# ScalarE issues the write of the turned gate weights to DRAM; covered waits are dropped, the gate rows are cleared late

## The diff under test

The write of the turned weights leaves SyncE's list (lead 2.8502) and enters ScalarE's (lead 0.3), where it is issued on ScalarE's own DMA queue. Experts 0 and 1 change places in the lists of TensorE and ScalarE. Waits that another wait or the order of a list covers are left out, among them those of `gates_to_all` for the products four chunks back; `y_made` counts pairs of experts. The clearing of the rows in `gates` moves to just ahead of GpSimd's main list.

```diff
-PE_ORDER = {"router": 5.3253, "expert0": -0.8039, "expert1": -0.1947, "expert2": -0.9119, "expert3": -1.0701,
+PE_ORDER = {"router": 5.3253, "expert0": -0.1947, "expert1": -0.8039, "expert2": -0.9119, "expert3": -1.0701,
             "output0": -2.9084, "output1": -3.1104, "conv": 7.8794}
-ACT_ORDER = {"token_silu": 8.4562, "high_tokens": 8.1367, "gap_tanh": 1.8324,
-             "expert_silu0": 0.0636, "expert_silu1": 0.4357, "expert_silu2": -0.2745, "expert_silu3": -0.4022,
+ACT_ORDER = {"token_silu": 8.4562, "high_tokens": 8.1367, "gap_tanh": 1.8324, "gates_to_rows": 0.3,
+             "expert_silu0": 0.4357, "expert_silu1": 0.0636, "expert_silu2": -0.2745, "expert_silu3": -0.4022,
              "output_silu0": -2.0012, "output_silu1": -2.4936}
...
-SP_ORDER = {"load": 13.7136, "gates_to_rows": 2.8502, "gates_to_all": 2.6221, "store": -3.1718}
+SP_ORDER = {"load": 13.7136, "gates_to_all": 2.6221, "store": -3.1718}
...
-            def gates_to_rows(n):
-                slot = pair(n) % PAIR_SLOTS
-                sp.wait_ge(gates_turned, pair(n) + 1)
-
-                if n >= 2 * PAIR_SLOTS:
-                    for m in (n - 2 * PAIR_SLOTS, n - 2 * PAIR_SLOTS + 1):
-                        sp.wait_ge(gates_in[m % GATE_SLOTS], 16 * (m // GATE_SLOTS + 1))
-                        sp.wait_ge(rows_in[m % GATE_SLOTS], 16 * (m // GATE_SLOTS + 1))
-                sp.dma_start(gates_dram[slot].rearrange("n h e (b c) -> (n h e b) c", c=BLOCK), weight_T[:, slot])\
-                    .then_inc(gates_out, 16)
-
             def gates_to_all(n):
-                sp.wait_ge(gates_out, 16 * (pair(n) + 1))
-
-                if n >= GATE_SLOTS:
-                    sp.wait_ge(high_products, n - GATE_SLOTS + 1)
-                    sp.wait_ge(low_products, n - GATE_SLOTS + 1)
-                if n == 0:
-                    sp.wait_ge(rows_cleared, 1)
+
+                if n % 2 == 0:
+                    sp.wait_ge(gates_out, 16 * (pair(n) + 1))
...
-            nc.gpsimd.memset(gates[:, :, :, E - SPREAD:], 0.0).then_inc(rows_cleared, 1)
-
...
+
+            nc.gpsimd.memset(gates[:, :, :, E - SPREAD:], 0.0)
...
-                nc.scalar.activation(ps_y[:, e], ps_y[:, e], ACT.Silu, bias=shift[:, 1 + e:2 + e])\
-                    .then_inc(y_made[e], 1)
+                silu = nc.scalar.activation(ps_y[:, e], ps_y[:, e], ACT.Silu, bias=shift[:, 1 + e:2 + e])
+                if e % 2 == 1:
+                    silu.then_inc(y_made[e // 2], 1)
...
+            def gates_to_rows(n):
+                slot = pair(n) % PAIR_SLOTS
+                act.wait_ge(gates_turned, pair(n) + 1)
+
+
+                act.dma_start(gates_dram[slot].rearrange("n h e (b c) -> (n h e b) c", c=BLOCK), weight_T[:, slot])\
+                    .then_inc(gates_out, 16)
...
             def products(n, e, where):
 
-                dve.wait_ge(gates_in[n % GATE_SLOTS], 16 * (n // GATE_SLOTS + 1))
-                for f in (e, e + 1):
-                    dve.wait_ge(y_made[f], n + 1)
                 return nc.vector.tensor_tensor(
...
             def expert(n, e):
-                if n == 0:
+
+
+                if n == 0 and e == 0:
                     pe.wait_ge(late_ready, 2)
-
-                elif e < 2:
+                elif n >= 1 and e == 0:
                     pe.wait_ge(low_products, n)
-                else:
+                elif n >= 1 and e == 2:
                     pe.wait_ge(sums_made, n)
-                pe.wait_ge(tok_hi_made, n + 1)
-                product(ps_y[:, e], e, [tok_hi[:, n % TOK_SLOTS]], [tok_lo[:, n % TOK_SLOTS]], tok_lo_made, n + 1)\
+                product(ps_y[:, e], e, [tok_hi[:, n % TOK_SLOTS]], [tok_lo[:, n % TOK_SLOTS]])\
                     .then_inc(expert_done[e], 1)
```

More of the change, by code:

```diff
@@ L240, in moe_conv_kernel @@
         rows_in = [sem(f"rows_in{n}") for n in range(GATE_SLOTS)]
-        rows_cleared = sem("rows_cleared")
         rows_spread = sem("rows_spread")
         expert_done = [sem(f"expert_done{e}") for e in range(E)]
-        y_made = [sem(f"y_made{e}") for e in range(E)]
+        y_made = [sem(f"y_made{2 * h}{2 * h + 1}") for h in range(E // 2)]
         low_products = sem("low_products")
@@ L356, in _ @@
             sp.dma_start(par[:, :], params).then_inc(params_in, 16)
-            ops = {"load": load, "gates_to_rows": gates_to_rows, "gates_to_all": gates_to_all, "store": store}
+            ops = {"load": load, "gates_to_all": gates_to_all, "store": store}
             for n in range(FIRST_LOADS):
                 load(n)
-            chunks = {"load": range(FIRST_LOADS, n_chunks), "gates_to_rows": pairs, "gates_to_all": every, "store": every}
+            chunks = {"load": range(FIRST_LOADS, n_chunks), "gates_to_all": every, "store": every}
             for name, n in program_order(SP_ORDER, chunks):
@@ L390, in whole_logits @@
                 pool.wait_ge(part_summed, pair(n) + 1)
-                if n >= 4:
-                    pool.wait_ge(signed_made, pair(n) - 1)
                 nc.gpsimd.tensor_tensor(logits[:, pair(n) % 2], part_sum[:, :, :],
@@ L399, in differences @@
                 pool.wait_ge(logits_made, pair(n) + 1)
-                if n >= 2:
-                    pool.wait_ge(beats_made, pair(n))
                 nc.gpsimd.tensor_tensor(
@@ L416, in signs @@
                 pool.wait_ge(flip_made, pair(n) + 1)
-                pool.wait_ge(half_made, pair(n) + 1)
-                if n >= 2:
-                    pool.wait_ge(sign_turned, pair(n))
                 nc.gpsimd.tensor_tensor(sign[:, :, :], flip[:, :, :], half[:, :, :], ALU.mult).then_inc(sign_made, 1)
@@ L424, in signed_logits @@
                 pool.wait_ge(sign_made, pair(n) + 1)
-                if n >= 2:
-                    pool.wait_ge(gap_made, pair(n))
                 nc.gpsimd.tensor_tensor(signed[:, :, :], sign[:, :, :], logits[:, pair(n) % 2], ALU.mult)\
@@ L433, in turn_sign @@
                 pool.wait_ge(tanh_made, pair(n) + 1)
-                if n >= 2:
-                    pool.wait_ge(weight_made, pair(n))
                 nc.gpsimd.tensor_tensor(turned_sign[:, :, :], sign[:, :, :],
@@ L454, in last_add @@
                 if n >= 2:
-                    for j in range(CO):
-                        pool.wait_ge(out_done[j], n - 1)
+                    pool.wait_ge(out_done[CO - 1], n - 1)
                 nc.gpsimd.tensor_tensor(mix[:, n % 2], acc[:, n % 2, 0], acc[:, n % 2, 1], ALU.add)\
@@ L460, in residual @@
             def residual(n):
-                for j in range(CO):
-                    pool.wait_ge(out_silu[j], n + 1)
+                pool.wait_ge(out_silu[CO - 1], n + 1)
                 nc.gpsimd.tensor_tensor(out_ring[:, :, out_place(n)], out_ring[:, :, out_place(n)],
@@ L505, in high_tokens @@
                 act.wait_ge(tok_silu, n + 1)
-                if n >= TOK_SLOTS:
-                    for e in range(E):
-                        act.wait_ge(expert_done[e], n - TOK_SLOTS + 1)
                 nc.scalar.activation(tok_hi[:, n % TOK_SLOTS], token_bank(n)[:, :], ACT.Copy).then_inc(tok_hi_made, 1)
@@ L513, in gap_tanh @@
                 act.wait_ge(gap_made, pair(n) + 1)
-                if n >= 2:
-                    act.wait_ge(sign_turned, pair(n))
                 nc.scalar.activation(tanh_gap[:, :], gap[:, :], ACT.Tanh).then_inc(tanh_made, 1)
@@ L520, in expert_silu @@
                 act.wait_ge(expert_done[e], n + 1)
-                nc.scalar.activation(ps_y[:, e], ps_y[:, e], ACT.Silu, bias=shift[:, 1 + e:2 + e])\
-                    .then_inc(y_made[e], 1)
+                silu = nc.scalar.activation(ps_y[:, e], ps_y[:, e], ACT.Silu, bias=shift[:, 1 + e:2 + e])
+                if e % 2 == 1:
+                    silu.then_inc(y_made[e // 2], 1)
             def output_silu(n, j):
                 act.wait_ge(out_done[j], n + 1)
-                if n >= OUT_CHUNKS:
+                if n >= OUT_CHUNKS and j == 0:
                     act.wait_ge(out_stored[n % OUT_CHUNKS], stored(n - OUT_CHUNKS))
@@ L530, in output_silu @@
                                      bias=shift[:, 1 + E + j:2 + E + j]).then_inc(out_silu[j], 1)
-            ops = {"high_late": high_late, "token_silu": token_silu, "high_tokens": high_tokens,
+            def gates_to_rows(n):
[3 more added lines that the diff above has]
+                    .then_inc(gates_out, 16)
+            ops = {"gates_to_rows": gates_to_rows, "high_late": high_late, "token_silu": token_silu, "high_tokens": high_tokens,
                    "gap_tanh": gap_tanh}
@@ L535, in _ @@
             ops |= {f"output_silu{j}": lambda n, j=j: output_silu(n, j) for j in range(CO)}
-            chunks = dict.fromkeys(ops, every) | {"gap_tanh": pairs}
+            chunks = dict.fromkeys(ops, every) | {"gap_tanh": pairs, "gates_to_rows": pairs}
             for name, n in program_order(ACT_ORDER, chunks, [(LATE_HIGH_AT[g], "high_late", g) for g in range(2)]):
@@ L592, in turn_logits @@
                 dve.wait_ge(router_done, n + 2)
```

(35 more changed lines are left out.)

## The computation

```python
tokens = silu(bn1(einsum('bchw,oc->bohw', x, w1)))           # 256 -> 128 channels, one token a pixel
logits = tokens @ router_w.T + router_b                      # 4 experts
probs = softmax(logits);  topw, topi = top_k(probs, 2)
topw = topw / sum(topw)
wd = zeros((N, 4)).at[arange(N)[:, None], topi].set(topw)    # a weight for each expert, two are zero
ye = silu(ebn(einsum('nc,eoc->neo', tokens, ew[:, :, :, 1, 1])))
out_moe = einsum('neo,ne->no', ye, wd)
return silu(bn3(einsum('bchw,oc->bohw', out_moe, w3))) + x   # x: (32, 256, 80, 80) float32
```

## Baseline

| | |
|---|---|
| time, median of 2 runs | 394.11 us (389.81 to 398.4) |
| the profiled execution | 390.55 us, span of its slowest core 389.0 us |
| spans of the 8 cores | 379.0 to 389.0 us |
| busy, share of the span | PE 92%, DVE 86%, ACT 68%, POOL 61% |
| DMA | 80.91 MB, mean 208 GB/s |
| chain that ended last, largest shares | DMA 39% (reading `gates` 27%, writing `gates_dram` 11%), PE 26% |
| granted TensorE clock of the slowest core | 0.983 |

### One profiled run, no edit

How to read it: one execution, slowest core, us unless ns; L and a number is a source line. 1 busy time by engine, 2 the same in 40 slices (tenths; PEclk the granted TensorE clock), 3 DMA queues, 4 the chain that set the end, 5 groups by cost and what they waited for, 6 DMA issues and landing times.

```text
span 389.0 us, 7617 instructions; the slowest of 8 cores (379.0 to 389.0 us)
## 1 busy us (share of the span) xinstructions
PE 356.2 (92%) x1231; PEld 216.2 (56%) x1231; DVE 334.0 (86%) x496; ACT 264.5 (68%) x431; POOL 239.0 (61%) x310
## 2 busy tenths in 40 slices
PE   5899699999998997999999999999999899879882
PEld 3355466666655654655566566665656455555450
DVE  6156899999997996998999999998999799989792
ACT  1357487777866775777777777776777677658761
POOL 6032336676765774675775767677577477767753
PEclk9699999999999999999999999999999999989998
DMA  7975575779788889787879989989998556357664
GB/s 194 320 243 73 120 178 190 218 189 254 200 234 226 237 202 225 196 234 232 240 194 272 236 183 273 235 205 245 212 233 222 175 215 190 93 162 219 180 208 163
DMA packets 46598, 80.91 MB, mean 208 GB/s; under 512 B 6472, under 2 KB 8648, under 8 KB 46552
## 3 DMA queue, kind: packets, MB, share of 16 engines
q1 hardware_dynamic: 46264, 79.90, 76.1%
q10 hardware_dynamic: 288, 0.52, 0.4%
HBM read 53.79 MB, written 26.62 MB: 207 GB/s over the span
## 4 chain that ended last, share of the span: by engine, by line
DMA 39%; PE 26%; issue 15%; DVE 10%; ACT 5%; SPq 2%; DVEq 1%; POOL 0%; ACTq 0%; POOLq 0%
DMA gates<-gates_dram 27%; DMA gates_dram<-weight_T 11%; PE ps_tok L740 5%; PE ps_y L724 4%; ACT ps_y L521 4%; PE ps_out L783 4%; PE ps_y L728 3%; PE ps_y L725 3%; PE ps_mix L783 2%; DVE acc L686 2%; DVE acc L662 2%; SPq L337 2%; DVE ps_y L662 1%; PE ps_logits L756 1%; PE ps_out L740 1%
## 5 line engine op out<-in xcount | busy, mean ns | idle before, releaser
L521 ACT ACTIVATE ps_y<-ps_y,shift 128x512 f32<-128x512 f32 x200 | 132.5, 664 | 28.6 <-PE ps_y L728 25.2
L457 POOL TENSOR_TENSOR mix<-acc 128x512 f32<-128x512 f32 x50 | 64.8, 1297 | 102.0 <-DVE acc L686 87.7
L724 PE MATMUL ps_y<-tok_hi,wT_hi 128*128 128x512 f32 x200 | 103.8, 519 | 17.5 <-DVE acc L662 10.6
L463 POOL TENSOR_TENSOR out_ring<-out_ring,x_ring 128x1024 f32<-128x1024 f32 x48 | 114.1, 2377 | 0.2 <-issue 0.2
L740 PE MATMUL ps_tok<-x_ring,w1T 128*128 128x512 f32 x176 | 84.9, 605 | 1.5 <-DVE w1T L581 0.8
L728 PE MATMUL ps_y<-tok_lo,wT_hi 128*128 128x512 f32 x200 | 79.1, 396 | 0.0
L725 PE MATMUL ps_y<-tok_hi,wT_lo 128*128 128x512 f32 x200 | 79.0, 395 | 0.0
L662 DVE TENSOR_TENSOR acc<-ps_y,gates 128x1024 f32<-128x1024 f32 x50 | 61.0, 1220 | 20.1 <-DMA gates<-gates_dram 20.0
L724 PEld LDWEIGHTS ps_y<-tok_hi,wT_hi 128*128 128x128 f32 x200 | 37.9, 189 | 66.5 <-issue 63.9
L676 DVE STREAM_SHUFFLE gates<-gates 128x1024 f32<-128x1024 f32 x50 | 67.8, 1356 | 0.1
L662 DVE TENSOR_TENSOR ps_y<-ps_y,gates 128x1024 f32<-128x1024 f32 x50 | 61.4, 1228 | 4.7 <-ACT ps_y L521 4.5
(11 more groups left out here) (75 smaller groups left out, 326.0 us busy)
## 6 DMA issues: line engine op xcount, KB each, us to landing
gates<-gates_dram SPq DMA_DIRECT2D x50, 512.0 KB, 7.2
x_ring<-x SPq DMA_DIRECT2D x48, 512.0 KB, 7.2
out<-out_ring SPq DMA_DIRECT2D x46, 512.0 KB, 5.7
out<-out_ring SPq DMA_DIRECT2D x8, 256.0 KB, 3.3
x_ring<-x SPq DMA_DIRECT2D x4, 256.0 KB, 9.1
gates<-gates_dram SPq DMA_DIRECT2D x50, 16.0 KB
gates_dram<-weight_T SPq DMA_DIRECT2D x25, 16.0 KB, 2.2
late_raw<-w_late ACTq DMA_DIRECT2D x1, 384.0 KB, 5.9
```

The lines of the kernel that those rows point to most:

```text
L457: nc.gpsimd.tensor_tensor(mix[:, n % 2], acc[:, n % 2, 0], acc[:, n % 2, 1], ALU.add)\
L463: nc.gpsimd.tensor_tensor(out_ring[:, :, out_place(n)], out_ring[:, :, out_place(n)], x_ring[:, :, x_place(n)], ALU.add).then_inc(res_adde ...
L521: nc.scalar.activation(ps_y[:, e], ps_y[:, e], ACT.Silu, bias=shift[:, 1 + e:2 + e])\
L724: nc.tensor.matmul(where, wT_hi[:, m0 + k], hi[k], start=(k == 0), stop=False)
```

## A guess before measuring

VectorE's list and the gates' trip through DRAM were taken to bound the kernel together; a loop of 21.25 us, cut to about 19.1, adds 5.4 us a pair, 130 us over 24 periods: 522 us, range 485 to 565.

## Timing with the edit

Change in run time: +18.6%.

The changed kernel takes 465.58 us (median of 11 runs, 462.52 to 476.75) against 395.99 us before (10 runs): a ratio of 1.186, 95% interval 1.179 to 1.194. In some runs the cores of one die show a lower granted clock and the time is longer (476.75 us with cores 4 and 5 at 0.888); ratios and intervals leave such runs out.

What follows compares the result with a forecast made beforehand.

Steps and rivals of the forecast that it cites:

- the place of the write: In ScalarE's list the write stands behind its pair's first expert SiLU, so it is issued about 7.5 us later.
- a loop once a pair: `mul01` of N - 1, expert product, SiLU, write, read, `spread_rows`, `mul01` of N, VectorE's work to `mul01` of N + 1.
- the rest of the change: Waits left out, late clearing and lighter SyncE list: worth a few us, since what is left out is covered anyway.
- the length of the loop: 21.25 us by the rows, about 19.1 us after quicker transfers, 5.4 more than now; 130 us over 24 periods.
- the 0.9 us allowance: An estimate taken off the read and the product, since transfers are spread over a longer time.
- The first term: From `mul01` of N - 1 through expert product to the end of the expert SiLU: 4.44 us.
- The second and third terms: Write's issue to read's, 3.83 us cut to 0.33 + 2.2; read's issue to `mul01`, 7.04 us less 0.9.
- the queue of its own: On ScalarE's own queue the write should need little more than issue and landing, 0.33 + 2.2 us.
- The path through the loop: After `mul01` of N, VectorE's work leads to `mul01` of N + 1, 5.94 us, then expert product, SiLU and write.

## Review

### Why the direction was right and the size wrong

**Right: the place of the write is the cause.** The prediction read from the leads that ScalarE's in-order list would hold the write of a pair until the first expert SiLU of the pair's own first chunk, and that this closes a loop once a pair. The trace after shows the write 6.8 us behind the turning of the weights instead of 0.5 us, and a period of 16.3 us where there were 13.7. With the write one chunk earlier in the same list, on the same queue and all else as changed, the kernel took 390.9 to 396.2 us in three runs (mean 392.7) against 465.6, and 0.997 (0.983 to 1.012) times the kernel before. That settles it: the late place in ScalarE's list costs some 73 us, and neither the dropped waits nor the reordered experts make the slowdown. A write put only one instruction earlier, ahead of the expert SiLU, gave back 15 us.

**Right in sign, too small: the rest of the change.** The prediction gave the dropped waits, the late clearing and the lighter SyncE list a few us. With the write put back on SyncE and all else as changed, the kernel took 384.5 us, 0.975 (0.967 to 0.984) times the kernel before: about 10 us. Which part of the rest earns them was not tried. The net loss of 70 us is thus, roughly, 10 us gained by the rest, 9 us lost by issuing the write from ScalarE at all (384 to 393 us), and 73 us lost by its late place.

**Wrong: the length of the loop.** The prediction summed 19.1 us a pair, and the kernel takes 16.28 over the same stretches (`mul01`, VectorE's product with the weights of experts 0 and 1, of the chunk before; write; read; `mul01`; and one chunk on). This step, the sum of the loop's terms, is the one that failed. Term by term, in the trace of the changed kernel:

| stretch | predicted us | measured us |
|---|---|---|
| `mul01` of the chunk before to the write's issue | 4.44 | 3.29 (200.59 to 203.88) |
| write's issue to read's issue | 2.53 | 1.50 (203.88 to 205.38) |
| read's issue to `mul01` (the 0.9 us allowance taken off here) | 6.14 | 5.62 (205.38 to 211.00) |
| `mul01` to the next chunk's `mul01` | 5.94 | 5.87 (211.00 to 216.87) |

The difference, 2.8 us in each of 24 periods, is 67 us: the forecast of 522 us less that is 455 us, some 10 us below the measured 465.6. About half of what is left is that this pair is a short one: the mean period is 16.47 us (403.5 us over 24.5 pairs).

- The first term was taken up to the *end* of the SiLU. The write was issued 0.07 us after the SiLU ahead of it *started*, which is 0.6 us less; it doesn't read what that SiLU makes, and it goes out while the activation still runs. The other half microsecond is TensorE: the prediction took the stretch from the kernel before, where the expert product of that chunk started 2.41 us after `mul01`; here it started after 1.87 us.
- The second and third terms were taken from transfers in a kernel that keeps the DMA engines busy (share 0.86 during a write's trip before), with a flat allowance of 0.9 us on the read. The late write itself empties them: SyncE stands waiting for it (297.1 us in all), and during its trip the DMA engines are 0.07 busy. So 16 KB land in 1.4 us instead of 2.2. The 2.2 us also ran from the issue to the landing already, so the 0.33 us of the issue were counted twice.
- The read's part was another one, too. Before, the shuffle that spreads the rows of experts 2 and 3 waited 0.53 us for the read, started 5.07 us after its issue, and `mul01` followed on VectorE without a wait. Here it starts after 2.35 us (205.38 to 207.73), and `mul01` itself waits, 1.39 us, for the large transfer of the read, issued at 205.96 and landed 4.88 us later.

**Wrong in the reason: the queue of its own.** The prediction let the write's trip fall because the write leaves SyncE's queue. On the same ScalarE queue, one chunk earlier, the trip takes 4.57 us with the DMA engines 0.69 busy; on SyncE's queue the kernel before had 1.59 us in its first pair with them 0.07 busy, and 3.83 us with them 0.86 busy. The idle engines made the trip short, not the queue. The Trainium skill, in "DMA: Bandwidth & Descriptors", section "Issuing engines are not separate DMA queues", says that transfers issued by different engines end up on the same 16 DMA engines and interleave, and that only issue time is saved. The trace agrees in that the own queue brought no shorter trip. It was not neutral either: issued at about the same place, right behind the turning, the write landed in 4.5 us (median) from ScalarE's queue and in 3.1 us from SyncE's, and the kernel took 393 against 384 us. Why the trip is longer from ScalarE's queue stays open.

**The path through the loop was partly another one.** The prediction went on from `mul01` along VectorE's list to the next chunk's `mul01`. The chain of the changed kernel goes from `mul01` at 211.00 to TensorE at 212.37 and stays there until 219.31, when the conv ends that the token SiLU waits for; that SiLU stands just ahead of the expert SiLU and the write. The predicted path was close behind: the second `mul01`, which it goes through, ended at 218.07, and the expert product that follows from it started at 218.73. So this moved the sum little, but it explains why the write ahead of the expert SiLU gained only 15 us and did not open the loop: conv and token SiLU were still in it.

### What to carry to other kernels

Before an issue moves into a compute engine's in-order list, look up the instruction ahead of it and what *that* one waits for; if it waits for work that the transfer feeds, the list closes a loop, and its cost comes once a period. A place one chunk too late cost some 73 us here. Size such a loop with transfer times of the state that the change brings about, idle DMA engines included, and count an issue that doesn't depend on the activation ahead of it from that activation's start, as the traces here show it. Do not book a gain for a queue of its own before a run shows one.

### What the hardware showed that was not expected

- A transfer issued by ScalarE goes out 0.07 us after the start of an activation of 0.66 us that stands ahead of it: behind the expert SiLU in all 25 pairs of the changed kernel's profiled core, and behind the token SiLU in nearly all pairs in which it was put ahead of the expert SiLU.
- Four more semaphore waits ahead of that issue move it to 0.29 us: with the write moved alone and its old waits kept, the first two pairs, which have none of them, show 0.07 us on all 8 cores, and most later pairs 0.29 us.
- A 16 KB write to DRAM took 1.4 us to land with the DMA engines 0.07 busy, and 4.5 us (median) on the same queue in the kernel with the write one chunk earlier, where they were 0.69 busy in the trip shown.
- A queue of its own did not shorten the write's way: issued right behind the turning of the weights, it took 4.3 to 4.5 us to land from ScalarE's queue and 2.4 to 3.6 us from SyncE's (medians of the 8 cores).
